# Mixture-of-experts layers around attention: half of the last row sums moved to accumulating transfers, and rank one-hots shared by two engines

### Which function is being tuned?

```python
# x: (8, 256, 256); 64 experts, the best K = 4 of each row, 64 slots per expert
x = x + 0.5 * ffn(layernorm(x))
x = x + attn(layernorm(x))            # 16 heads of 128, 4 key/value heads
x = x + 0.5 * ffn(layernorm(x))

def ffn(x):
    scores = softmax(flat @ Wr + router_bias)
    topk_scores, topk_idx = top_k(scores, 4); topk_scores /= topk_scores.sum(-1)
    pos = rank of (row, k) among the rows sent to the same expert; valid = pos < 64
    xb[eid, pos] = flat[tok]
    yb = (silu(xb @ Wg) * (xb @ Wu)) @ Wd
    out[tok] += yb[eid, pos] * (w * valid)         # four routed rows summed per row
    return out + sum over s of (silu(flat @ Sg[s]) * (flat @ Su[s])) @ Sd[s]
```

### What does the change do?

In the last layer, batches 4 to 7 (`EARLY = 4`) load only the first two of each row's four routed rows; GpSimd then issues, after that load has landed, a transfer that adds the other two onto them. VectorE sums the two remaining rows and adds them to x, and only then adds the down product. The stores of these batches wait for the down product's add. In the first layer GpSimd makes the one-hots of columns 0 to 3, VectorE those of columns 4 to 7 in one operation, and the table waits for both.

```diff
--- before.py
+++ after.py
@@ -903,7 +903,7 @@
             "xt_psum logits_t_psum logits_psum rank_psum table_psum gu_psum down_psum")
         e_t_psum, e_gu_psum, e_y_psum = m.sems("e_t_psum e_gu_psum e_y_psum")
 
-        scale_ready, mask_added, where_ready = m.sems("scale_ready mask_added where_ready")
+        scale_ready, mask_added, where_ready, where_upper_ready = m.sems("scale_ready mask_added where_ready where_upper_ready")
 
         w_dma = [m.sem(f"w_dma{n}") for n in range(RING)]
         slot_dma = [m.sem(f"slot_dma{n}") for n in range(SLOTBUFS)]
@@ -1007,7 +1007,7 @@
 
                     pool.wait_ge(rank_ready, b + 1)
                     need(pool, table_psum, b - 1)
-                    for jk in range(J * K):
+                    for jk in range(K):
                         op = pool.tensor_scalar(where[b % 2][:, jk, :], W["rank_number"][:, :], rank[:, b, jk:jk + 1], None,
                                                 ALU.is_equal)
                     op.then_inc(where_ready, 1)
@@ -1084,6 +1084,7 @@
                 def table(b):
 
                     pe.wait_ge(where_ready, b + 1)
+                    pe.wait_ge(where_upper_ready, b + 1)
                     pe.wait_ge(tagged_ready, b + 1)
                     for jk in range(J * K):
                         for odd in range(2):
@@ -1401,6 +1402,11 @@
                     dve.drain()
                     dve.tensor_reduce(rank[:, b, :], chosen_rank.rearrange("p j k e -> p (j k) e"), AX.X, ALU.add
                                       ).then_inc(rank_ready, 1)
+                    dve.drain()
+                    need(dve, table_psum, b - 1)
+                    dve.tensor_tensor(where[b % 2][:, K:J * K, :], W["rank_number"][:, :].unsqueeze(1).to_broadcast([P, K, CAP]),
+                                      rank[:, b, K:J * K].unsqueeze(2).to_broadcast([P, K, CAP]), ALU.is_equal
+                                      ).then_inc(where_upper_ready, 1)
 
                 def unit_hidden(u):
                     q, n = slice(2 * (u % 2), 2 * (u % 2) + 2), 2 * bank_of(u)
@@ -1591,10 +1597,17 @@
         total = m.sb("total", [P, J, D])
         combined, out_dma = m.sems("combined out_dma")
         gather_dma = [m.sem(f"gather_dma{n}") for n in range(NB)]
+        sum_dma = [m.sem(f"sum_dma{n}") for n in range(NB - EARLY)]
         parts = (columns, shared)
 
         def exists(b):
             return not isinstance(b, int) or b < NB
+
+        def halves_of(b):
+            return gathered[b][:, :, :].rearrange("p (j k) d -> p j (k d)", k=K)[:, :, 0:K // 2 * D]
+
+        def rows_of(b, n):
+            return W["routed"].rearrange("(b j p n k) d -> b n p j (k d)", p=P, j=J, n=2, k=K // 2)[b, n]
 
         with nc.Block() as block:
 
@@ -1610,11 +1623,17 @@
 
                 sp.wait_ge(experts.y_psum, experts.at(experts.QUADS))
                 for b in range(NB):
-                    sp.dma_start(gathered[b][:, :, :].rearrange("p (j k) d -> p j (k d)", k=K),
-                                 W["routed"].rearrange("(b j p k) d -> b p j (k d)", p=P, j=J, k=K)[b]
-                                 ).then_inc(gather_dma[b], DMA)
+                    if b < EARLY:
+                        sp.dma_start(gathered[b][:, :, :].rearrange("p (j k) d -> p j (k d)", k=K),
+                                     W["routed"].rearrange("(b j p k) d -> b p j (k d)", p=P, j=J, k=K)[b]
+                                     ).then_inc(gather_dma[b], DMA)
+                    else:
+                        sp.dma_start(halves_of(b), rows_of(b, 0)).then_inc(gather_dma[b], DMA)
                 for b in range(NB):
-                    sp.wait_ge(combined, at(b + 1))
+                    if b < EARLY:
+                        sp.wait_ge(combined, at(b + 1))
+                    else:
+                        sp.wait_ge(shared.x_added, at(b + 1))
                     sp.dma_start(a["out"].rearrange("b (j p) d -> b p j d", p=P)[b], W["x"][:, b, :, :]).then_inc(out_dma, DMA)
                 sp.wait_ge(out_dma, NB * DMA)
 
@@ -1625,6 +1644,9 @@
                 router.pool_dispatch(pool, LAST, 1)
                 pool.wait_ge(W["routed_zeroed"], 4 * DMA)
                 experts.pool_steps(pool)
+                for b in range(EARLY, NB):
+                    pool.wait_ge(gather_dma[b], DMA)
+                    pool.dma_start(halves_of(b), rows_of(b, 1), accum_op=ALU.add).then_inc(sum_dma[b - EARLY], DMA)
 
             @block.tensor
             def _(pe):
@@ -1712,6 +1734,15 @@
                     dve.tensor_tensor(total[:, :, :], sums[:, :, 0, :], sums[:, :, 1, :], ALU.add)
                     dve.drain()
                     dve.tensor_tensor(W["x"][:, b, :, :], W["x"][:, b, :, :], total[:, :, :], ALU.add).then_inc(combined, 1)
+                    dve.drain()
+
+                def routed_half_summed(b):
+
+                    dve.wait_ge(sum_dma[b - EARLY], DMA)
+                    rows = gathered[b][:, :, :].rearrange("p (j k) d -> p j k d", k=K)
+                    dve.tensor_tensor(total[:, :, :], rows[:, :, 0, :], rows[:, :, 1, :], ALU.add)
+                    dve.drain()
+                    dve.tensor_tensor(W["x"][:, b, :, :], W["x"][:, b, :, :], total[:, :, :], ALU.add)
                     dve.drain()
 
 
@@ -1734,8 +1765,8 @@
                         routed(b - EARLY - 1)
                 routed(3)
                 for b in range(EARLY, NB):
+                    routed_half_summed(b)
                     shared.dve_add(dve, b)
-                    routed(b)
 
 
 def gather_rows(pool, W, slot_at, gathered, done, which):
```

### What does the profiler show before the change?

How to read it: one execution, slowest core, us unless ns; L and a number is a source line. 1 busy time by engine, 2 the same in 40 slices (tenths; PEclk the granted TensorE clock), 3 DMA queues, 4 the chain that set the end, 5 groups by cost and what they waited for, 6 DMA issues and landing times. The chain is left out here.

```text
span 839.1 us, 19615 instructions
## 1 busy us (share of the span) xinstructions
PE 781.0 (93%) x6713; PEld 736.0 (88%) x6713; DVE 601.2 (72%) x1589; ACT 520.2 (62%) x1410; POOL 345.4 (41%) x479
## 2 busy tenths in 40 slices
PE   2997899977999999999999999999999989999895
PEld 1896778977999999999999999999999978988794
DVE  5675443566887888888888888888878864545478
ACT  3552454325877977977877877877877863245330
POOL 3677751427630364364364364454104004326500
PEclk9999999999999999999999999999999998999998
DMA  8670698535930011011000000100000009945392
GB/s 289 222 272 7 197 342 278 182 95 172 348 106 1 21 33 54 20 32 48 26 27 31 27 26 22 33 20 17 2 1 10 2 1 293 322 123 168 101 397 102
DMA packets 86195, 93.85 MB, mean 112 GB/s; under 512 B 6824, under 2 KB 78634, under 8 KB 85906
## 3 DMA queue, kind: packets, MB, share of 16 engines
q1 hardware_dynamic: 76688, 72.30, 26.4%
q0 software_dynamic: 9216, 20.17, 7.4%
q10 hardware_dynamic: 194, 0.14, 0.1%
HBM read 63.84 MB, written 38.34 MB: 122 GB/s over the span
## 5 line engine op out<-in xcount | busy, mean ns | idle before, releaser
L2103 ACT ACTIVATE attn_prob<-attn_ps_s,attn_neg_max 128x256 f32<-128x256 f32 x256 | 118.8, 472 | 24.5 <-DVE attn_neg_max L2204 24.0
L425 POOL DMA_INDIRECT slot_x<-all_route_xn,all_scatter_at x64 | 63.2, 988 | 114.6 <-DVE all_route_xn L416 96.9
L2124 ACT ACTIVATE attn_ot_hi<-attn_ps_o,all_bias 128x256 fp32r<-128x256 f32 x128 | 60.6, 474 | 64.3 <-PE attn_ps_o L62 63.5
L2209 DVE TENSOR_TENSOR attn_prob_t_lo<-attn_ps_pt,attn_prob_t_hi 128x512 fp32r<-128x512 f32 x128 | 87.3, 682 | 0.6 <-ACT attn_prob_t_hi L2111 0.5
L2204 DVE TENSOR_REDUCE attn_neg_max<-attn_ps_s 128x2 f32<-128x512 f32 x128 | 86.9, 679 | 0.0
L2230 DVE SCALAR_TENSOR_TENSOR attn_ot_lo<-attn_ps_o,all_bias,attn_ot_hi 128x256 fp32r<-128x256 f32 x128 | 61.3, 479 | 26.7 <-ACT attn_ot_hi L2124 25.7
L2000 PE MATMUL attn_ps_pt<-all_ident,attn_prob 128*128 128x128 f32 x512 | 77.2, 273 | 3.4 <-DVE attn_prob L2225 2.7
L2026 PE MATMUL attn_ps_y<-all_wo_hi,attn_ot_lo 128*128 128x256 f32 x256 | 75.7, 296 | 3.1 <-DVE attn_ot_lo L2230 3.0
L2111 ACT ACTIVATE attn_prob_t_hi<-attn_ps_pt 128x512 fp32r<-128x512 f32 x128 | 76.8, 600 | 0.4 <-PE attn_ps_pt L2000 0.4
L60 PE MATMUL attn_ps_s<-attn_keys_hi,attn_qt_lo 128*128 128x256 f32 x256 | 72.5, 283 | 0.0
L61 PE MATMUL attn_ps_o<-attn_prob_t_lo,attn_vals_hi 128*128 128x256 f32 x256 | 72.4, 283 | 0.0
(11 more groups left out here) (382 smaller groups left out, 2612.3 us busy)
## 6 DMA issues: line engine op xcount, KB each, us to landing
routed<-all_zeros SPq DMA_DIRECT2D x4, 2048.0 KB, 18.4
experts_weights<-routed SPq DMA_DIRECT2D x8, 1024.0 KB, 13.1
slot_x<-all_zeros SPq DMA_DIRECT2D x2, 2144.0 KB, 15.0
experts_slot_in<-slot_x SPq DMA_DIRECT2D x16, 268.0 KB, 2.8
ffn_weights<-in_L_ffn_Wg SPq DMA_DIRECT2D x16, 256.0 KB, 3.8
ffn_weights<-in_L_ffn_Wu SPq DMA_DIRECT2D x16, 256.0 KB, 4.4
ffn_weights<-in_L_ffn_Wd SPq DMA_DIRECT2D x16, 256.0 KB, 5.2
slot_y<-ffn_slot_out SPq DMA_DIRECT2D x16, 256.0 KB, 5.5
```

What stands on the lines that cost most here:

```text
L425: pool.indirect_dma_start(self.W["slot_x"], bass.IndirectOffsetOnAxis(ap=self.scatter_at[n][:, jk:jk + 1], axis=0), self.columns.xn[n][:, ...
L2103: op = act.activation(prob[c % 2][:, j, :], ps_s[c % 2][:, j, :], ACT.Exp, bias=neg_max[c % 2][:, j:j + 1], accum_out=row_sum[c % 2][:, j: ...
L2209: dve.tensor_tensor(prob_t[c % 2][1][:, :, :], ps_pt[c % 2][:, :, :], prob_t[c % 2][0][:, :, :].bitcast(F32), ALU.subtract).then_inc(pt_re ...
```

### What were the times without the change?

| | before |
|---|---|
| median of 3 runs | 837.32 us |
| profiled execution, its own time | 840.84 us |
| its span | 839.1 us |
| PE busy | 781.0 us (93%) |
| DVE busy | 601.2 us (72%) |
| ACT busy | 520.2 us (62%) |
| POOL busy | 345.4 us (41%) |
| mean granted TensorE clock | 0.986 |
| issue of the eight loads of routed rows (L1613) | 795.8 to 799.8 us |

### What happened to the run time?

Change in run time: -0.5%.

| | before | after |
|---|---|---|
| median | 837.30 us (19 runs, 835.8 to 841.8) | 834.11 us (19 runs, 830.91 to 838.27) |
| profiled execution / span | 840.84 / 839.1 us | 835.95 / 834.2 us |
| DVE busy | 601.2 us | 598.9 us |
| POOL busy | 345.4 us | 336.5 us |
| mean granted TensorE clock | 0.986 | 0.987 |

The ratio is 0.995, 95% interval 0.9935 to 0.9965; the medians are 3.2 us apart, the two profiled spans 4.9 us. The forecast was 832.3 us with a range of 829.5 to 836.5.

What follows compares the result with a forecast made beforehand. VectorE set the end of the tail before; after the change TensorE's down products would limit it. Tail 3.4 us plus first layer 1.7 us gave 5.1 us off 837.3, so 832.3 us, range 829.5 to 836.5.

Steps and rivals of the forecast that it cites:

- The tail, 3.4 us forecast: Last four batches: VectorE drops 5.2 us of work, TensorE becomes the limit, last add until 833.2 us; 3.4 us gained.
- TensorE's products 3.69 us: Tail: one batch of TensorE's down products takes 3.69 us; batch 6 done at 828.8 us, batch 7 at 832.4.
- The first layer, 1.7 us forecast out of a table 2.3 us earlier: First layer: last table 2.3 us earlier, of which about 1.7 us survives the experts' stage.
- GpSimd's four marks: First layer: GpSimd marks ranks with four marks instead of eight, about 1.7 us where it took 3.32.
- VectorE's operation: First layer: VectorE pays an estimated 0.45 us a batch, and the last two batches pass that on.
- The transfers, forecast to be early: Tail: plain loads, 6 MB, in by about 812 us; accumulating transfers have slack, first sum wanted at 822.9, last some 829.6.
- The named way to a slower kernel: Tail: accumulating transfers over 8 us each, one after the other; last sum about 841, end 842 us; chance of slower 0.07.

### Why was the prediction right, and what it left out?

The forecast was 832.3 us, 5.1 less than before; the kernel took 834.11 in the first measurement (3.2 less, ratio 0.995, interval 0.9935 to 0.9965) and 832.96 in a second one beside its own 837.84 (4.9 less, ratio 0.9939, interval 0.9918 to 0.996).

**Main cause.** VectorE set the end, and it lost a 1.22 us sum of 1024 columns in each of the last four batches (4 to 7). TensorE's last two groups of down products, those of batches 6 and 7, then became the limit: batch 6 is written into the PSUM bank that the add of batch 4's product frees, and that add now comes behind two operations on routed rows. Between the start of the tail's first routed sum and the last write of x the traces show 30.45 us before and 27.01 after. With this part alone, and the first layer as before, the kernel took 834.86 us against 838.66 on the same chip; with the first layer's part alone it took 836.58. Some of those 3.8 us are the clock's: the tail's part alone ran at a mean clock of 0.990 to 0.994 and the kernel before at 0.983 to 0.993, and against its six runs at 0.991 or more the gain is 2.4 us.

**The tail, 3.4 us forecast.** This step held, mechanism and size, at full clock. It said that VectorE would drop 5.2 us of work, and that TensorE would take 1.8 back because the first add comes later. The profile of the changed kernel shows 3.44 us, with the products of batch 6 from 823.82 and VectorE waiting 0.38 and 1.40 us for the last two. Moving batch 4's add ahead of batch 3's sums of routed rows, with no work changed, made the tail 1.31 us shorter still (25.70 us), which shows that TensorE's late start was the limit and not VectorE's work.

**What it left out: the clock.** The forecast gave TensorE's products 3.69 us whatever stands ahead of them. The change made TensorE stand 1.94 us there instead of 0.41, and in three of five profiles with this tail the granted clock then fell to 0.50, the 1.2 GHz level: the same products took 5.38 us and the tail 28.7 us in place of 27.0. So the tail is worth 3.4 us in some executions and 1.8 in others. That the longer wait brings the fall about is what these counts suggest (three of five against none of three); no run sets the clock itself. No profile with a wait of under half a microsecond there (the kernel before, the first layer's part alone) shows the fall, nor does the one with the wait removed, which has one of 0.66 us a batch later.

**The first layer, 1.7 us forecast out of a table 2.3 us earlier.** GpSimd's four marks took 1.72 us as forecast, VectorE's operation 0.43 us (0.45 forecast), and the last table came 3.16 us earlier in the profile pair, 2.6 us between the two kernels that had only one part each. The forecast charged VectorE's operation in full to the path in the last two batches, and that was too much: in the pair GpSimd's last two groups of marks shrank by 1.98 and 1.60 us, and all that came back between them was a wait of 0.53 us for VectorE. The token list gained 1.8 and 1.2 us in these pairs, since VectorE reads the table behind two operations of a shared unit. Alone this part is worth 2.1 us by the medians (ratio 0.9973, interval 0.9954 to 0.9992, or 0.7 to 3.9 us). The forecast gave no working for how much of the lead survives up to the end, so that its 1.7 lies near 2.1 is in part luck. In the profile of the changed kernel the shift was 2.85 us at the end of the last experts and 1.45 us at the first routed sum: TensorE ran some 3 us longer at half clock behind the experts, though it had stood the same 1.8 us there. Both numbers belong to the single execution. The kernel with only the tail's part, whose first layer is that of before, came out of the experts 4.1 us earlier than the kernel before. And of eight profiles four have half clock behind the experts and four do not: from the start of the last experts' last products to the first routed sum it took 17.6 us in the four at full clock, 18.9 and 19.0 with some 3 us of half clock, and 20.3 in the two with some 6 us. That 1.45 and the tail's 3.44 us add up to the 4.9 us between the two spans is arithmetic of this pair, not a measure of the two parts.

**The transfers, forecast to be early.** Plain loads were said to be in by about 812 us with the accumulating ones in slack. GpSimd issued the accumulating transfers from 808.1 to 812.3 us, each after its plain load had landed, and they took 7.1 to 12.3 us, so the last was in by 824.6 at the latest, and VectorE asked for it at 828.15. That was right for the time but tighter than said: in another execution, in which TensorE kept full clock behind the experts and the tail began 2.7 us sooner after the loads' issue, VectorE waited 0.39 us for the last of them, with 0.91 us left before it would have cost time. Writing plainly instead of adding (half of the routed rows left out) cut landing to 6.7 us and left the time at 832.37 against 832.96 us. The named way to a slower kernel, over 8 us per transfer one after the other, did not come about, as the four overlapped.

What stays open is the difference between the two measurements of the same change, 3.2 and 4.9 us, and with it how much of the missing 1.9 us of the first one is the clock's. The two intervals overlap. Both kernels scatter by 5 to 8 us, and longer runs have a lower mean clock: among the 19 runs of before that stood beside the kernels with one part each, those at 0.983 took 842.56 and 844.24 us, those at 0.993 took 836.55 and 838.87. The medians therefore also compare how often the clock fell, which no run here controls; a kernel with 15 filler matmuls behind the last experts took 832.98 us at full clock in that place, but three profiles had full clock there without them.

### What carries over to other kernels?

When work is taken off the engine that sets the end, ask which operation of the old order released the next engine: here the add that frees a PSUM bank was moved behind the sums, and a third of the gain (1.8 of 5.2 us) went back through it; putting the first add ahead returned 1.31 us of the tail in a profile at no work. A wait that a change opens in TensorE is to be priced at its length and, as a second case, with the next group at half clock. For changes of half a per cent, time the parts alone, compare distances inside a stage and not absolute positions of two profiles, and look at the mean clocks of the runs before adding up medians.

### What was not expected of the hardware?

Accumulating transfers from DRAM into SBUF moved 200 to 226 GB/s with the DMA engines full, where plain loads just before moved 402; the same transfers without the addition ran with 342 to 377 GB/s in their windows. GpSimd needed 1.30 us to issue an accumulating one and 0.73 us for a plain one of the same shape. The Trainium skill, "Collectives: The Full Stack", section "The bandwidth ceiling: the fold count and why AG ≠ RS ≠ AR", states that a ReduceScatter runs at about half the rate of an AllGather because its add needs two source reads. The halved rate here agrees with that, but no run tells the two reads apart from other causes.

TensorE's clock fell to 0.50 around single waits of 1.8 to 1.96 us, in some executions of one program and not in others: behind the last experts while TensorE still stood, in the tail 0.5 to 1.4 us after it had begun to work again.
